# Last two layers of a four-layer network joined into one block each, and the local layers' softmax moved between engines

**Trace summary.** The page is one execution under the profiler, slowest core; times in us unless marked ns, Lnnn a source line. Parts: engine busy times, 40 slices in busy tenths (PEclk is TensorE's granted clock), DMA queues, the critical chain, the costliest instruction groups (busy, mean ns, idle before and its releaser), DMA issues. The chain is left out here.

```text
span 2897.3 us, 53660 instructions
## 1 busy us (share of the span) xinstructions
PE 2555.9 (88%) x20836; PEld 1536.5 (53%) x20836; DVE 1842.1 (64%) x3378; ACT 1547.6 (53%) x2938; POOL 1198.6 (41%) x1567
## 2 busy tenths in 40 slices
PE   4777799999999999897897699986869999969998
PEld 3555477777777777575565333334322222236666
DVE  7783466777676676684684566654668888832323
ACT  3443566666666665574564366652116777744333
POOL 4571466666666666551441266650013333300000
PEclk6878799999999999999998699996979999979999
DMA  4000201001010010210110210100023000000000
GB/s 143 31 2 1 70 22 26 22 23 26 19 26 24 20 25 5 80 39 12 31 35 12 88 55 33 34 9 2 0 74 101 26 25 26 17 1 1 1 0 14
DMA packets 53674, 86.97 MB, mean 30 GB/s; under 512 B 17871, under 2 KB 23634, under 8 KB 52283
## 3 DMA queue, kind: packets, MB, share of 16 engines
q1 hardware_dynamic: 53436, 83.71, 10.0%
HBM read 46.12 MB, written 7.34 MB: 18 GB/s over the span
## 5 line engine op out<-in xcount | busy, mean ns | idle before, releaser
L1403 POOL TENSOR_TENSOR l_probs<-l_probs,l_row_inv 128x1024 f32<-128x1024 f32 x256 | 481.6, 1902 | 288.9 <-DVE l_row_inv L1514 288.9
L2624 DVE TENSOR_REDUCE l_lowest<-bank 128x1 f32<-128x1024 f32 (+7 forms) x512 | 486.7, 983 | 155.7 <-PE bank L2536 81.3
L2699 ACT ACTIVATE l_probs_T<-bank 128x512 f32<-128x512 f32 (+3 forms) x896 | 439.7, 555 | 267.5 <-PE bank L2554 264.5
L1526 DVE CUSTOM_DVE_ANT_0 l_probs<-bank,l_neg_bias 128x1024 f32<-128x1024 f32 x256 | 303.2, 1222 | 200.5 <-PE bank L1433 200.4
L1597 ACT COPY l_probsT<-bank 128x512 f32<-128x512 f32 x256 | 149.8, 585 | 297.9 <-PE bank L1450 297.9
L1587 ACT ACTIVATE l_probs<-l_probs,l_neg_max 128x1024 f32<-128x1024 f32 x256 | 292.6, 1146 | 13.1 <-DVE l_neg_max L1526 9.6
L2533 PE MATMUL bank<-l_k_rows,l_q_rows 72*128 72x512 bf16 (+2 forms) x896 | 271.4, 376 | 27.2 <-DMA l_q_rows<-l_parts_q 21.5
L2554 PE MATMUL bank<-l_q_rows,l_k_rows 120*128 120x512 bf16 (+3 forms) x896 | 261.9, 362 | 20.4 <-POOL l_q_rows L2459 17.6
L1450 PEld LDWEIGHTS bank<-ident,l_probs 128*128 128x128 f32 x2048 | 219.3, 141 | 102.3 <-POOL l_probs L1403 87.9
L1433 PE MATMUL bank<-l_k,l_q 64*128 64x512 f32 x1024 | 259.3, 625 | 10.4 <-DVEq L48 6.1
L2571 PE MATMUL bank<-l_probs_T,l_v_pair 128*32 128x512 f32 (+3 forms) x1792 | 251.0, 560 | 11.3 <-issue 4.3
(11 more groups left out here) (341 smaller groups left out, 4170.3 us busy)
## 6 DMA issues: line engine op xcount, KB each, us to landing
l_rot_across<-l_rot SPq DMA_DIRECT2D x256, 64.0 KB, 2.0
l_k_rows<-l_parts_k SPq DMA_DIRECT2D x64, 144.0 KB
l_q_rows<-l_parts_q SPq DMA_DIRECT2D x192, 48.0 KB
f1l_v_skewed<-f1l_v SPq DMA_DIRECT2D x64, 130.0 KB, 2.4
f_coef<-in_L_up_weights SPq DMA_DIRECT2D x3, 1536.0 KB, 12.1
f_coef<-in_L_down_weights SPq DMA_DIRECT2D x9, 512.0 KB, 3.8
f_w<-in_L_w SPq DMA_DIRECT2D x2, 2304.0 KB
l_parts_q<-l_parts SPq DMA_DIRECT2D x4, 768.0 KB, 4.4
```

The lines of the kernel that those rows point to most:

```text
L1403: nc.gpsimd.tensor_tensor(p, p, rinv[:, u:u + 1].broadcast_to([P, L]), ALU.mult).then_inc(p_full.sem, 1)
L1526: nc.vector.tensor_tensor_reduce(probs[:, n % RING, j, :], slots[j][:, :], nbias[:, odd, j, c0:c0 + L], 1.0, HUGE, ALU.add, ALU.min, nmax[ ...
L2624: v_.tensor_reduce(low[:, j, 0, qt:qt + 1], s_slot[place["scores", p, n] % 2][:, 0:seen(qt)], AX.X, ALU.min).then_inc(s_free, 1)
L2699: nc.scalar.activation(pT[:, slot_of(t - 1, n), c0:c1], ring[bank][:, c0 - half * 512:512], ACT.Exp, scale=-1.0).then_inc(e_full, 1)
```

**Timings so far.**

| what | us |
|---|---|
| median of 3 executions (2899.77 to 2903.33) | 2900.3 |
| the profiled execution's own time | 2899.02 |
| its span | 2897.3 |
| PE busy over the span | 2555.9 |
| DVE / ACT / POOL busy | 1842.1 / 1547.6 / 1198.6 |
| local layer: DVE copy of turned probabilities, one of the two halves | 0.69 |
| local layer: DVE maximum over 128 x 1024 | 1.21 |
| layer 2, experts: one chunk of the up-projection to the next (2023.37 to 2025.09) | 1.72 |
| layer 2, experts: DVE product 1.23, reduction 1.91, sum 0.29; tile to tile (2038.97 to 2042.63) | 3.66 |
| layer 1's attention: GpSimd's product of 128 x 1024, mean (page) | 1.902 |
| layer 3: one unit to the next (2655.42 to 2670.14, two units) | 7.36 |
| layer 3: last eviction of the experts to the end of the span (2884.01 to 2897.3) | 13.3 |

**Computes.**

```python
# local attention, per window of 64 queries and 128 keys
sim = jnp.einsum('bhwid,bhwjd->bhwij', bq, bk); sim = jnp.where(mask, -max, sim)
attn = jax.nn.softmax(sim, axis=-1); out = jnp.einsum('bhwij,bhwjd->bhwid', attn, bv)
x = x + o @ wo                       # then norm, w1, a * gelu(g), w2, residual
# layer 2 behind its attention
x = layernorm(x + o @ Wo.T + bo)
shared = swiglu(x @ w_in.T) @ w_out.T;  h = swiglu(x @ w1.T)
x = layernorm(x + shared + sum_e (h * gate[:, e]) @ w2[e].T)
# layer 3 behind its attention
x = layernorm(x + o @ Wo.T + bo)
acc = gelu(x @ Ws1 + bs1) @ Ws2 + bs2 + sum_e gate[:, e] * (gelu(x @ W1[e] + b1[e]) @ W2[e] + b2[e])
x = layernorm(x + acc / sqrt(1.25))
```

**Modification.** In a local layer VectorE subtracts each head's row maximum from the scores and writes the difference to SBUF; ScalarE makes one exponential of all eight heads of a tile in place, where before it made eight with the maximum as bias. Both halves of the turned probabilities are copied by ScalarE. TensorE's next scores wait for the subtraction, not for the exponentials. At the layer's end the last group's norm is placed behind the first four products of the feed-forward part.

In layers 2 and 3 projection, norm, router, experts and second norm are one block over all four groups, without a loop. The router's weights are loaded with the experts' weights during the attention, and its bias is added by VectorE. In layer 2 GpSimd sums a tile's eight products in three halving additions and a fourth onto x. In layer 3 the four shared units come first, then 8 experts for each group; the shared bias is added to x by GpSimd, and each group is stored to the output once its norm is done. The new classes Project and Router hold the instructions of project_tokens and route, cut by engine.

```diff
@@ -1927,7 +1927,7 @@
                               start=True, stop=True).then_inc(v_full, 1)
                 u = n - 2
                 if live(u):
-                    need(pe, e_done, u)
+                    need(pe, s_taken, u)
                     for j in range(2):
                         pe.matmul(s_bank[:, j * 512:(j + 1) * 512], tables.eye_b[:, :],
                                   tables.mask_b[:, min(u % TPB, 1), :, :].rearrange("p a b -> p (a b)"),
@@ -2079,15 +2079,14 @@
                     if u == 0:
                         dve.wait_ge(kept, 16)
                     v_.tensor_tensor(tile(u), tile(u), y_bank[:, 0:C], ALU.add).then_inc(y_added, 1)
-                u = n - 3
-                if live(u):
-                    dve.wait_ge(pt_full[0], u + 1)
-                    v_.tensor_copy(probsT[:, 0:512], t_bank[0][:, :]).then_inc(pt_ready[0], 1)
                 u = n - 2
                 if live(u):
                     dve.wait_ge(s_full, u + 1)
-                    v_.tensor_reduce(nmax[:, u % 2, :], s_bank[:, :].rearrange("p (h q) -> p h q", q=P), AX.X, ALU.max,
-                                     negate=True).then_inc(max_ready, 1)
+                    s3 = s_bank[:, :].rearrange("p (h q) -> p h q", q=P)
+                    c.step(v_.tensor_reduce(nmax[:, u % 2, :], s3, AX.X, ALU.max, negate=True))
+                    v_.tensor_tensor(probs[:, u % 2, :].rearrange("p (h q) -> p h q", q=P), s3,
+                                     nmax[:, u % 2, :].unsqueeze(2).broadcast_to([P, F1_HEADS, P]), ALU.add
+                                     ).then_inc(s_taken, 1)
                 if live(n):
                     dve.wait_ge(squared, 2 * n + 2)
                     c.step(v_.tensor_reduce(ss[:, n % 2, 0, :], heads(sq[:, :]), AX.X, ALU.add))
@@ -2108,18 +2107,19 @@
                     stats_of(STATS_AT[n])
                 if n in SCALE_AT:
                     scale_of(SCALE_AT[n])
-            product(0)
-            product(1)
-            stats_of(NG - 1)
-            product(2)
-            scale_of(NG - 1)
+            for m in range(F1_CHUNKS):
+                product(m)
             for g in range(1, NG):
                 product(F1_CHUNKS * g)
+                if g == 1:
+                    stats_of(NG - 1)
                 if last and g >= 2:
                     norm.vector_scale(dve, c, g - 2)
                 add_down(g - 1)
...
@@ -2188,8 +2188,9 @@
                     a_.copy(v[:, n % VR, :, 0:F1_D], heads(v_bank[:, :])).then_inc(v_ready, 1)
                 u = n - 3
                 if live(u):
-                    act.wait_ge(pt_full[1], u + 1)
-                    a_.copy(probsT[:, 512:1024], t_bank[1][:, :]).then_inc(pt_ready[1], 1)
+                    for half in range(2):
...
@@ -2200,18 +2201,12 @@
                         act.wait_ge(rT_full, 2 * u + half + 1)
                         a_.copy(out, t_bank[half][:, :].rearrange("p (c q) -> p c q", q=P)).then_inc(qkT_ready, 1)
                 u = n - 2
-                for half in range(2):
-                    if live(u):
-                        if half == 0:
-                            act.wait_ge(max_ready, u + 1)
-                        for i in range(4 * half, 4 * half + 4):
-                            ins = a_.activation(probs[:, u % 2, i * P:(i + 1) * P], s_bank[:, i * P:(i + 1) * P], ACT.Exp,
-                                                bias=nmax[:, u % 2, i:i + 1])
-                        if half == 1:
-                            ins.then_inc(e_done, 1)
-                    if half == 0 and live(n):
-                        act.wait_ge(ss_ready, n + 1)
-                        inverse_root(rn[:, n % 2, :], ss[:, n % 2, 2, :], ss[:, n % 2, 1, :], r_ready)
+                if live(u):
+                    act.wait_ge(s_taken, u + 1)
...
@@ -2221,12 +2216,13 @@
             gelu(1)
             take_h(1)
             gelu(2)
-            rstd_of(NG - 1)
             for g in range(1, NG):
                 gelu(F1_CHUNKS * g)
                 if last and g >= 2:
                     store(g - 2)
                 gelu(F1_CHUNKS * g + 1)
+                if g == 1:
+                    rstd_of(NG - 1)
                 if last:
...
-        l2_ffn(k, w)
...
+    def tensor_turn(self, pe, g):
+        need(pe, self.taken, g - 1)
+        for i in range(GROUP):
+            mm = pe.transpose(self.k.ps_turned[g % 2][:, i * P:(i + 1) * P], self.o_tok[:, GROUP * g + i, :],
+                              self.k.ident[:, :])
+        mm.then_inc(self.turned, 1)
+
+    def tensor_y(self, pe, g):
+        pe.wait_ge(self.taken, g + 1)
+        need(pe, self.y_added, g - 1)
+        for i in range(GROUP):
+            mm = pe.matmul(self.k.ps_out[g % 2][:, i * C:(i + 1) * C], self.oT[:, g % 2, i * P:(i + 1) * P],
+                           self.wo[:, :], start=True, stop=True)
+        mm.then_inc(self.y_full, 1)
...
+    def vector_add(self, dve, g):
+        x = self.k.x_tok[:, g * 512:(g + 1) * 512]
+        dve.wait_ge(self.y_full, g + 1)
+        self.k.nc.vector.tensor_tensor(x, x, self.k.ps_out[g % 2][:, :], ALU.add).then_inc(self.y_added, 1)
+        dve.wait_ge(self.y_added, g + 1)
...
+def l2_tail(k, o_tok, wo, w):
...
+            first.tensor(pe, 0)
+            for g in range(NG):
+                if g + 1 < NG:
+                    first.tensor(pe, g + 1)
+                up(g)
+                if g == NG - 2:
+                    pe.wait_ge(first.xT_ready, NG)
+                    router.tensor(pe)
+            for g in range(NG):
+                shared(g)
+            pe.wait_ge(router.taken, 1)
+            for g in range(NG):
+                for i in range(GROUP):
+                    experts(GROUP * g + i)
+                    if g >= 1 and i == 3:
+                        second.tensor(pe, g - 1)
+            second.tensor(pe, NG - 1)
...
+            for g in range(NG):
+                project.scalar_take(act, g)
+            for g in range(NG):
+                first.scalar_root(act, g)
+            for g in range(2):
+                first.scalar_store(act, g)
+            for n in range(N_UP):
+                act.wait_ge(u_full, n + 1)
+                need(act, hid_ready, n - 1)
+                nc.scalar.activation(silu[:, n % 2, :], slot(n)[:, 0:512], ACT.Silu).then_inc(silu_ready, 1)
+                if n in (NP - 1, 2 * NP - 1):
+                    first.scalar_store(act, n // NP + 2)
+            router.scalar(act)
+            for g in range(NG):
+                second.scalar_root(act, g)
+                second.scalar_store(act, g)
+            act.wait_ge(second.xT_ready, NG)
...
+            for g in range(NG):
+                project.vector_add(dve, g)
+                first.vector_stats(own, g)
+            for g in range(NG):
+                first.vector_scale(dve, own, g)
+            dve.wait_ge(first.xn_ready, NG)
+            for n in range(N_UP):
+                dve.wait_ge(silu_ready, n + 1)
+                v_.tensor_tensor(hid[:, n // NP, n % NP, :], slot(n)[:, 512:1024], silu[:, n % 2, :], ALU.mult
+                                 ).then_inc(hid_ready, 1)
+
+            def add_shared(g):
+
+                dve.wait_ge(z_full, g + 1)
+                if g == 0:
+                    dve.wait_ge(first.turned, NG)
+                v_.tensor_tensor(group(g), group(g), k.ps_out[g % 2][:, :], ALU.add).then_inc(z_added, 1)
+
+            add_shared(0)
+            router.vector_logits(dve, own)
+            router.vector_groups(own)
+            add_shared(1)
+            add_shared(2)
+            router.vector_experts(own)
+            add_shared(3)
+            router.vector_gates(own)
+            for t in range(TILES):
+                dve.wait_ge(r_full, t + 1)
+                need(dve, summed, t - 1)
+                v_.tensor_tensor(prod[:, t % 2, :, :], slot(t).rearrange("p (e c) -> p e c", c=C),
+                                 router.gates[:, t, :].unsqueeze(2).broadcast_to([P, EXPERTS, C]), ALU.mult
+                                 ).then_inc(r_free, 1)
+                if t % GROUP == 1 and t > GROUP:
+                    dve.wait_ge(summed, t // GROUP * GROUP)
+                    second.vector_stats(own, t // GROUP - 1)
+                elif t % GROUP == 2 and t > GROUP:
+                    second.vector_scale(dve, own, t // GROUP - 1)
+            dve.wait_ge(summed, TILES)
+            second.vector_stats(own, NG - 1)
+            second.vector_scale(dve, own, NG - 1)
+            dve.wait_ge(second.xn_ready, NG)
...
+        @block.gpsimd
+        def _(pool):
+            g_ = nc.gpsimd
+            c = Count(pool, own_pool)
+            for t in range(TILES):
+                if t % GROUP == 0:
+                    pool.wait_ge(z_added, t // GROUP + 1)
+                pool.wait_ge(r_free, t + 1)
+                p = prod[:, t % 2, :, :].rearrange("p e c -> p (e c)")
```

(156 more changed lines are left out.)

417 lines of the change are left out of this document (142 added, 275 removed).

**Forecast.** TensorE was taken to bound the local tiles and layer 2's tail after the first up-projection; gains of 8 (local layers), 50 (layer 2) and 38 (layer 3), 96 from 2900.3, gave 2804 us, range 2778 to 2828.

**Effect.** New time over old: 0.9624, so faster.

The kernel after takes 2791.7 us (median of 4, 2789.95 to 2794.65) against 2900.3 before: a ratio of 0.9624, with an interval of 0.9608 to 0.9641. In the profiled executions the span went from 2897.3 to 2788.1 us, that is 109.2 us less.

A forecast was written before the change was run, and what follows sets the result against it.

The forecast's parts named there:

- 8 us for the local layers: Ends of the two local layers: two more products and up-projections run during VectorE's DMA wait, 5 us each, 8 together after some loss.
- 50 for what follows layer 2's attention: Layer 2 behind its attention, 179 us before: 126 in all expected, 50 of the 53 us taken for the lower granted clock.
- 38 for layer 3's tail: Layer 3 behind its attention: batch wait, separate router, bias matmuls and last turn go; end at 2859 us, 38 gained.
- the 36 units remain at 7.36 us: Layer 3's tail: its 36 units were to keep the old rate of 7.36 us each.
- the whole wait of 14.25 us at the boundary: Layer 3's tail: the wait of 14.25 us between the two batches of units was to go.
- 255 us from the first eviction to the last: Layer 3's tail: first unit evicted at about 2594 us, the last 255 us later, then 10 for norm and store.
- The loss that the forecast had taken off: Local layers' ends: some loss, not sized separately, in tiles where a group's norm falls, leaving 8 us for both layers.
- 0 to 0.2 us a tile: Local layers' softmax: VectorE's swap of a copy for a subtraction fits under TensorE's 8.79 us tile; 0 to 0.2 us gained.
- The feared case: Subtraction and second copy fully on 32 local tiles (57 us), GpSimd adds 8 us a tile (72): about 2,933 us; slower 0.03.
- an estimate of 3.3: Layer 2's experts: GpSimd's four chained adds take 3.3 us a tile, just fitting under TensorE's 3.5.
- a forecast stretch of 129 us: Layer 2 behind its attention: 179 us before, 126 summed from its parts, with 50 of the 53 us gain taken.
- The wait of 8 us for the gates: Layer 2's tail: after two expert tiles, a wait of about 8 us for the router's gates, within the 126 in all.

**Why the prediction was right, and where its terms were off.**

The change took 108.6 us (2900.3 to 2791.7); 96 had been forecast, for 2804 us, with a range of 2778 to 2828. By stages the forecast was 8 us for the local layers, 50 for what follows layer 2's attention (its tail) and 38 for layer 3's tail; the traces show 12.5, 50.7 and 48.1. The main cause of the outcome is that TensorE, which sets these stages, stands less between their parts. The two tails fell from 186.4 to 135.7 and from 332.5 to 284.4 us, 98.8 of the 109.2 us by which the span shrank, and in them TensorE stood 37.4 us where it had stood 96.3. The other 39.8 us are TensorE's busy time: it made fewer matmuls, its granted clock was 0.89 and 0.96 of full where it had been 0.79 and 0.93, and the trace counts part of its wait for itself (below) as busy (276.8 us in layer 3's tail with that wait put back, 269.1 without).

- **Order of the stages, 28 us, shown.** With projection, router and experts put back one after another, inside the joined blocks, the kernel took 2821.0 us; the two tails grew by 13.2 and 14.4 us. From the attention's end to VectorE's first result of the experts (the head of the tail) TensorE then stood some 16 us in each layer instead of 6, and its granted clock there was 0.59 and 0.68 of full instead of 0.73 and 0.82; 0.50 is the level of 1.2 GHz, 1.00 that of 2.4 GHz, and a mean between tells that both were granted. The Trainium skill, page "TensorE: Matmul & The Clock Gate", section "Loop structure matters more than you think", says that "Whether your matmuls stay warm is determined by your loop nest", with a long wait for data between matmuls as the bad case. The trace agrees: where TensorE works almost without a gap, in layer 3's units after (234.63 us busy of 235.00), the clock reads 1.00.
- **TensorE's wait for itself in layer 3, 12.7 us, shown.** The forecast had said that the 36 units remain at 7.36 us. This is the step that failed. Before, the up-projection of a unit waited for the end of the down-projection that TensorE had itself issued just ahead of it; after, it doesn't, and a unit takes 7.01 us. With that one wait put back the unit was 7.39 us and the tail 297.1 us instead of 284.4. The wait stands in the code before and not in the code after; the forecast priced only what lay between units and took the rate from the old trace.
- **The cut between layer 3's batches, 7.7 us, shown.** The forecast said that the whole wait of 14.25 us at the boundary goes. With the cut put back the two units around it took 21.76 us instead of 14.02, and the tail was 9.4 us longer. The old wait contained a unit's ordinary work. The forecast's sum held less than its sentence: 255 us from the first eviction to the last, 10 less than the 265.3 before. At its own 7.36 us the 35 steps would be 257.6, so the 255 is also a little short.
- **End of the local layers, 10.4 us, shown; forecast 8.** With the last group's norm put back ahead of the products, VectorE again stood 9.80 us for the transfer with the products queued behind it, TensorE stood 8.93 us for VectorE, and the two layers took 446.6 us instead of 436.2. The loss that the forecast had taken off was not there.
- **The softmax, forecast 0 to 0.2 us a tile, measured 0.1.** With the old one put back the kernel took 2791.8 us, the same; a tile took 8.78 us instead of 8.68. TensorE bounds the tile (8.65 us busy of 8.70), and neither VectorE's subtraction (1.23 us) nor ScalarE's single exponential lies in its way. The feared case, both passes coming fully onto the cycle, did not come.
- **GpSimd's sum, 6.8 us in the profiled execution; it fits as forecast.** Its four additions took 2.9 us a tile (1.27, 0.72, 0.46 and 0.45), 3.2 from one tile to the next, an estimate of 3.3 having been made against TensorE's 3.5. With the sum put back on VectorE layer 2's tail was 142.6 us instead of 135.7. By the medians that kernel was 13.3 us slower, with executions 10 us apart, so the price isn't known better than that.
- **Layer 2's tail as a whole, right partly by luck.** Of a forecast stretch of 129 us (126, and 3 held back for the clock) it came out at 127.7, from the attention's end to the last norm. Inside it terms cancel. The first up-projection began after 15.8 us, for 15 forecast. The wait of 8 us for the gates shrank to 0.23 on TensorE, because the work ahead of it took longer: the router's matmuls 4.0 us for 3, the sixteen chunks of the up-projection 31.0 for 27.5, the shared part 8.1 for 7. The chunks' excess lies in the last four, behind the router's narrow matmuls, which took 9.8 us at a granted clock of 0.71 where four chunks ahead of them took 6.9.

Put back one at a time, these pieces come to about 69 us (28 + 12.7 + 7.7 + 10.4 + 3 for the softmax + 6.8) of the 109; they needn't add up, as one loss can hide another. What remains was read from the traces and not tried apart. In layer 2 the head was 60.0 us before and is 41.1 with the stages in order in one block. Within these 18.9 us lies the router as a block of its own: TensorE waited 4.56 us for weights that were loaded only there and then made 32 matmuls, half of them for the bias, at 0.53 us each and a granted clock of 0.50 between 1985 and 2005 us. Layer 2's own cut between batches, where TensorE stood 7.62 us, and layer 3's last store (13.3 us from the last eviction to the end, now 8.4) are the other parts that can be named. How these share the rest stays open.

**What to carry to other kernels.**

Where one engine sets a stage, look at what it does between stages: a block's end, a loop over batches or a router that all must wait for costs its standing time and, on TensorE, a lower granted clock around it. When nothing but the order was put back, two heads of 19 and 28 us became 41 and 48, with the router in them, and the kernel lost 28 us. When a rewrite drops a wait, price it in every repetition, 0.38 us in each of some 35 units here, and don't take the rate from the old trace. An idle time ahead of an instruction is not what its cause costs: the work that would fill it anyway must be taken off (14.25 us of wait, 7.7 of cost).

**What was not expected of the hardware.**

VectorE's scaling of a group, four instructions on SBUF data, took 1.11 to 1.12 us where GpSimd was idle and about 3.2 while GpSimd was adding. Timeline of VectorE in the kernel after, while GpSimd adds:

```profile
2028.00 3.16 DVE L447 TENSOR_SCALAR x_tok<-x_tok,f2b_mean_var,f2b_rstd 128x128 f32<-128x128 f32 x4
```

and in the kernel with the sum put back on VectorE, where GpSimd has nothing to do in that stretch:

```profile
2033.40 1.11 DVE L447 TENSOR_SCALAR x_tok<-x_tok,f2b_mean_var,f2b_rstd 128x128 f32<-128x128 f32 x4
```

GpSimd's additions in that stretch of the kernel after, by its timeline, are no longer than elsewhere (1.27, 0.72, 0.46 and 0.45 us in the first tile); one of them, begun while VectorE was scaling:

```profile
2028.49 1.26 POOL L3043 TENSOR_TENSOR f_half<-f_prod 128x512 f32<-128x512 f32 x1
```

So moving the sum to GpSimd costs VectorE some 2 us at each of the three norms that fall among the experts (3.16, 3.24 and 3.24 us). The kernel loses less by it: TensorE stood 1.17, 1.24 and 1.24 us for these scalings. The Trainium skill, page "SBUF — State Buffer", section "Who interferes with whom", says that VectorE's scaling of SBUF data by scalars can take a port pair that it shares with GpSimd, and that whoever comes second then waits for the other's whole instruction. The 3.16 us against 1.11 agree with that; that the port is the cause is argued, not shown, by these runs.
